# Attention probabilities kept in near and far tiles, and weighed in 12 narrower steps instead of 8 of full width

## The diff under test

The near probabilities of a half go to `near_t` (18 blocks a head, 2 buffers) and the far ones to `far_t` (3 buffers instead of 2), where before both lay in `wt` (24 blocks a head) so that six key blocks had four query blocks side by side. A weigh step now takes either the near or the far blocks of a key: 12 steps a half (6 near, 6 far) of 1 to 4 blocks, where there were 8 of 4. Two of them stand in the same iteration. The blocks of the second half are taken in rising order, the buffers are waited for at other places, END_AT is 40 instead of 46, and the merge's first loads are issued at another iteration and wait for less. The diff, without renamings elsewhere:

```diff
--- before.py
+++ after.py
@@ -153,7 +153,7 @@
 
         batch = (qs_0, ks_0, gs_0, slab_0, q_in, k_in, g_in, slab_in, consts_set)
         project(nc, a, line_d, slab_d, fill, ident, q_d, k_d, far_d, v_d, gate_d, ks_0, consts_set, first_batch)
-        near_0 = keep("wt0", [P, 4, 24, P])
+        near_0 = keep("near_t0", [P, 4, 18, P])
         merge_in = [sem(f"merge_in{k}") for k in range(CHUNKS)]
         merge_w, bias_zero = sem("merge_w"), sem("bias_zero")
         flat = near_0[:].rearrange("p h c n -> p (h c n)")
@@ -453,18 +453,20 @@
 NR = 16
 NH = 2 * NU
 NX = NH * NR
-NEAR_A = (((0, 1), (0, 1), (3, 0, 1), (1, 5, 2)), ((5, 2, 6), (6, 7, 4), (6, 7), (6, 7)))
-NEAR_B = (((2,), (3, 2), (2, 4), (3, 4)), ((3, 4), (3, 5), (5, 4), (5,)))
-FAR = ((((3, 0, 1), (0, 3, 1), (5, 2, 1)), ((5, 0, 2), (4, 0, 2)), ((6, 0, 4),), ((7, 0, 4),)),
-       (((2, 1, 1), (7, 0, 1), (4, 3, 1)), ((3, 2, 2), (2, 2, 2)), ((1, 0, 4),), ((0, 0, 4),)))
+NEAR_A = (((0, 1), (0, 1), (0, 1, 2), (1, 2, 3)), ((4, 5, 6), (4, 5, 6), (4, 5), (5, 6)))
+NEAR_B = (((2,), (2, 3), (3, 4), (5, 4)), ((2, 3), (7, 3), (6, 7), (7,)))
+NEAR_AV = (((1, 0, 4), (2, 0, 4), (0, 0, 3), (3, 1, 3), (4, 2, 2), (5, 3, 1)),
+           ((6, 0, 4), (5, 0, 4), (7, 1, 3), (4, 0, 3), (3, 0, 2), (2, 0, 1)))
+FAR = ((((6, 0, 4),), ((7, 0, 4),), ((5, 0, 3), (3, 0, 1)), ((4, 0, 2), (0, 3, 1))),
+       (((1, 0, 4),), ((0, 0, 4),), ((2, 1, 3), (4, 3, 1)), ((3, 2, 2), (7, 0, 1))))
 NF = 4 * len(FAR[0])
-SPOT = (1, 2, 4, 0, 5, 3)
-AV_KEYS = ((1, 2, 0, 3, 5, 4, 6, 7), (6, 5, 7, 4, 2, 3, 1, 0))
-AV_FAR = (None, None, 0, 0, 1, 1, 2, 3)
-AV_STEP = (0, 2, 4, 6, 8, 10, 12, 14)
-AV_N = len(AV_STEP)
-FREE_AT = {0: 3, 4: 4, 8: 6}
-FAR_AT, AV_AT, RAW_AT, INV_AT, END_AT = 6, 10, 25, 33, 46
+FAR_AV = (((0, 6, 0, 4, 0), (1, 7, 0, 4, 0), (2, 5, 0, 3, 0), (2, 3, 0, 1, 3), (3, 4, 0, 2, 0), (3, 0, 3, 1, 2)),
+          ((0, 1, 0, 4, 0), (1, 0, 0, 4, 0), (2, 2, 1, 3, 0), (2, 4, 3, 1, 3), (3, 3, 2, 2, 0), (3, 7, 0, 1, 2)))
+FAR_READ = (1, 2, 4, 6)
+AV_STEP = (0, 2, 3, 5, 6, 6, 7, 9, 11, 12, 13, 14)
+NEAR_N = len(NEAR_AV[0])
+AV_N = NEAR_N + len(FAR_AV[0])
+FAR_AT, AV_AT, RAW_AT, INV_AT, END_AT = 6, 10, 25, 33, 40
 assert REACH <= 2 * P and NF == NR and AV_N == len(AV_STEP) and AV_STEP[-1] < NR
 
 
@@ -473,26 +475,17 @@
     return SIDE - (i * P - LO)
 
 
-def spot(s, j):
-
-    return SPOT[j] if s == 0 else 5 - SPOT[7 - j]
-
-
-def far_place(half, s, f):
-
-    pieces = FAR[s][f]
-    j, q, n = pieces[0]
-    b = 4 * spot(s, j) + q
-    step = 4 * spot(s, pieces[1][0]) + pieces[1][1] - b
-    if n == 1:
-        return half[:, b:b + step * (len(pieces) - 1) + 1:step, :]
-    return half.rearrange("p (g b) n -> p g (b n)", b=step)[:, b // step:b // step + 2, b % step * P:(b % step + n) * P]
+def place(s, j, c):
+
+    if s == 0:
+        return 4 * j + c if j < 4 else 14 + c if j == 4 else 3
+    return 4 * (j - 4) + c if j >= 4 else 16 + c if j == 3 else 3
 
 
 def attend(nc, a, batch, q_d, k_d, far_d, v_d, gate_d, slab_d, neg_d, rc_d, ot_d, ident, xg_d, acc_d, fill, filled, near_0, first_loads):
 
 
-    NG, NFB = 3, 2
+    NG, NFB = 3, 3
     with ExitStack() as es:
         def sb(name, shape, dt=F32):
@@ -508,7 +501,7 @@
         gbias = [sb(f"gbias{k}", [P, WIDE]) for k in range(NG)]
         tot = [sb(f"tot{k}", [P, N]) for k in range(2)]
         probs = [sb(f"probs{k}", [P, 5 * P]) for k in range(2)]
-        wt = [near_0, sb("wt1", [P, 4, 24, P])]
+        near_t = [near_0, sb("near_t1", [P, 4, 18, P])]
         load_chunk, w_o, b_o, merge_w, bias_zero = first_loads
         far_t = [sb(f"far_t{k}", [P, 4, 512]) for k in range(NFB)]
         negm = [sb(f"negm{k}", [P, NR]) for k in range(2)]
@@ -535,7 +528,7 @@
         block = es.enter_context(nc.Block())
         assert SPARE // RT // FILL * 9 <= NX
 
-        FIRST_LOADS = NX - NR + AV_AT + AV_STEP[-1] + 1
+        FIRST_LOADS = NX - 2 * NR + END_AT - 3
         MORE_LOADS = NX - NR + END_AT - 3
 
         def where(x):
...
@@ -554,8 +547,7 @@
 
         def block_of(x):
 
-            q = x // 4 % 4
-            return q if x // NR % 2 == 0 else 7 - q, x % 4
+            return x // 4 % NI, x % 4
 
         @block.sync
         def _(sp):
@@ -661,7 +653,7 @@
                     sp.dma_start(xg_d[row:row + FILL * RT, :].rearrange("(n p k) e -> p n (k e)", p=P, k=2),
                                  fill[:].rearrange("p (o e) -> p o e", o=1).to_broadcast([P, FILL, 2 * XW])).then_inc(filled, 16)
                 if x == FIRST_LOADS:
-                    sp.wait_ge(weighed, (NH - 1) * AV_N)
+                    sp.wait_ge(weighed, (NH - 2) * AV_N + NEAR_N)
                     load_chunk(sp, 0)
                     sp.dma_start(w_o, a["wo"].rearrange("(c p) n -> p c n", p=P)).then_inc(merge_w, 16)
                     sp.wait_ge(bias_zero, 1)
@@ -705,7 +697,7 @@
                     gated(x)
                 if x >= NR and x % NR == NG:
                     split_neg(x // NR - 1)
-            pool.wait_ge(weighed, (NH - 1) * AV_N)
+            pool.wait_ge(weighed, (NH - 2) * AV_N + NEAR_N)
             pool.memset(b_o, 0.0).then_inc(bias_zero, 1)
 
         @block.tensor
@@ -777,15 +769,18 @@
                     pe.wait_ge(v_in[k], (h // 4 + 1) * 16)
                     if h >= 1:
                         pe.wait_ge(raw_done, h)
-                j = AV_KEYS[s][m]
-                if AV_FAR[m] is not None:
-                    pe.wait_ge(far_exp, h * NF + 4 * AV_FAR[m] + 4)
+                if m < NEAR_N:
+                    j, q, n = NEAR_AV[s][m]
+                    c = place(s, j, q)
+                else:
+                    f, j, q, n, c = FAR_AV[s][m - NEAR_N]
+                    pe.wait_ge(far_exp, h * NF + 4 * f + 4)
                 for hh in range(4):
-                    if m < AV_N - 2:
-                        of = wt[h % 2][:, hh, 4 * spot(s, j):4 * spot(s, j) + 4, :].rearrange("p c n -> p (c n)")
+                    if m < NEAR_N:
+                        of = near_t[h % 2][:, hh, c:c + n, :].rearrange("p c n -> p (c n)")
                     else:
-                        of = far_t[m - AV_N + 2][:, hh, :]
-                    mm = pe.matmul(po[32 * hh:32 * hh + 32, :], vs[k][:, j, 32 * hh:32 * hh + 32], of,
+                        of = far_t[(4 * h + f) % NFB][:, hh, c * P:(c + n) * P]
+                    mm = pe.matmul(po[32 * hh:32 * hh + 32, q * P:(q + n) * P], vs[k][:, j, 32 * hh:32 * hh + 32], of,
                                    start=m == 0, stop=m == AV_N - 1, skip_group_check=True)
                 mm.then_inc(weighed, 1)
 
@@ -808,7 +803,7 @@
         def _(dve):
             def indicate(hh):
                 dve.wait_ge(ind_in, 16)
-                dve.tensor_copy(ks[1][96:128, hh, :], wt[1][96:128, 0, 0:NI, :].rearrange("p c n -> p (c n)")).then_inc(consts_set, 1)
+                dve.tensor_copy(ks[1][96:128, hh, :], near_t[1][96:128, 0, 0:NI, :].rearrange("p c n -> p (c n)")).then_inc(consts_set, 1)
 
             def bias_and_max(x):
                 u, h, r = where(x)
@@ -829,11 +824,11 @@
                 i, hh = block_of(x)
                 s, q = h % 2, i % 4
                 dve.wait_ge(turned_b, x + 1)
-                if r in FREE_AT and h >= 2:
-                    dve.wait_ge(weighed, (h - 2) * AV_N + FREE_AT[r])
-                at = [4 * spot(s, j) + q for j in NEAR_B[s][q]]
+                if r == 0 and h >= 2:
+                    dve.wait_ge(weighed, (h - 2) * AV_N + NEAR_N)
+                at = [place(s, j, q) for j in NEAR_B[s][q]]
                 step = at[1] - at[0] if len(at) > 1 else 1
-                dve.tensor_copy(wt[h % 2][:, hh, at[0]:at[-1] + 1:step, :], pb[:, 0:len(at), :]).then_inc(copied_b, 1)
+                dve.tensor_copy(near_t[h % 2][:, hh, at[0]:at[-1] + 1:step, :], pb[:, 0:len(at), :]).then_inc(copied_b, 1)
 
             def read_neg(h):
                 dve.wait_ge(neg_turned, h + 1)
@@ -879,28 +874,22 @@
 
             def exp_far(h, t):
                 s, f, hh = h % 2, t // 4, t % 4
+                g = 4 * h + f - NFB
                 w = sum(n for _, _, n in FAR[s][f]) * P
-                if t == 0 and h >= 2:
-                    act.wait_ge(weighed, (h - 1) * AV_N)
-                if hh == 0 and f >= 2 and h >= 1:
-                    act.wait_ge(weighed, (h - 1) * AV_N + AV_N - 3 + f)
+                if hh == 0 and g >= 0:
+                    act.wait_ge(weighed, g // 4 * AV_N + NEAR_N + FAR_READ[g % 4])
                 act.wait_ge(far_done, h * NF + t + 1)
-                of = bank(h * NF + t)[:, 0:w]
-                if f >= 2:
-                    act.activation(far_t[f - 2][:, hh, :], of, ACT.Exp).then_inc(far_exp, 1)
-                else:
-                    of = of.rearrange("p (c n) -> p c n", c=len(FAR[s][f]))
-                    act.activation(far_place(wt[h % 2][:, hh], s, f), of, ACT.Exp).then_inc(far_exp, 1)
+                act.activation(far_t[(4 * h + f) % NFB][:, hh, 0:w], bank(h * NF + t)[:, 0:w], ACT.Exp).then_inc(far_exp, 1)
```

(10 more changed lines are left out.)

## The computation

```python
scores = jnp.einsum('bhid,bhjd->bhij', q, k) * scale + gated_bias
attn = jax.nn.softmax(scores, axis=-1)
out = jnp.einsum('bhij,bhjd->bhid', attn, v)
...
x = _layernorm(x + attention(x))
x = _layernorm(x + ffn(x))
```

## Baseline

| | us |
|---|---|
| median of 3 runs | 3463.22 |
| lowest and highest | 3454.35, 3473.37 |
| the profiled execution's own time | 3468.84 |
| its span in the profile | 3467.1 |
| TensorE busy (matmuls) | 3138.9 |
| VectorE busy | 2117.4 |
| ScalarE busy | 2062.1 |
| GpSimd busy | 1292.3 |

### One profiled run, no edit

One profiled execution on the slowest core, in us unless ns is written; L12 is line 12 of the kernel. 1 busy time (PEld: TensorE's weight loads), 2 busy tenths in 40 slices (PEclk: granted clock), 3 DMA queues, 4 the chain that ended last, 5 costly groups with the idle time before them and its releaser, 6 DMA issues. The chain is left out here.

```text
span 3467.1 us, 58261 instructions
## 1 busy us (share of the span) xinstructions
PE 3138.9 (91%) x18920; PEld 2063.5 (60%) x18920; DVE 2117.4 (61%) x5230; ACT 2062.1 (59%) x4107; POOL 1292.3 (37%) x1772
## 2 busy tenths in 40 slices
PE   7968999999999999999999968562999999999992
PEld 4644555545555455554555537451888888888881
DVE  6868999988998899998989847452111111111116
ACT  4547999989999899998999952010332323232321
POOL 3435444444444444444444411434222222232321
PEclk9998999999999999999999988665999999999996
DMA  7882324333232433324233324423566666566656
GB/s 234 284 281 70 81 65 88 73 91 80 69 80 69 94 74 80 80 68 91 68 86 77 69 77 160 142 70 132 176 209 195 216 196 219 189 209 202 213 190 217
DMA packets 286770, 464.87 MB, mean 134 GB/s; under 512 B 58482, under 2 KB 195316, under 8 KB 267794
## 3 DMA queue, kind: packets, MB, share of 16 engines
q1 hardware_dynamic: 250002, 409.69, 40.4%
q0 software_dynamic: 25728, 34.82, 4.7%
q10 hardware_dynamic: 10752, 16.78, 1.3%
HBM read 316.25 MB, written 144.45 MB: 133 GB/s over the span
## 5 line engine op out<-in xcount | busy, mean ns | idle before, releaser
L824 DVE CUSTOM_DVE_ANT_0 tot<-sc,gbias 128x1024 f32<-128x1024 f32 x1024 | 1239.4, 1210 | 30.5 <-POOL gbias L685 30.2
L685 POOL TENSOR_SCALAR gbias<-slab_a,gs 128x484 f32<-128x484 f32 x1024 | 687.2, 672 | 872.4 <-DVE negm L824 848.9
L878 ACT ACTIVATE probs<-tot,negm 128x640 f32<-128x640 f32 (+2 forms) x1024 | 767.2, 749 | 44.8 <-DVE negm L824 36.3
L1434 ACT ACTIVATE f_hid<-f_ph,f_w_up 128x256 f32<-128x256 f32 (+1 forms) x584 | 268.6, 460 | 679.6 <-PE f_ph L1393 674.6
L727 PE MATMUL sc<-ks,qs 120*128 120x512 bf16 x2048 | 616.1, 382 | 41.7 <-PEq L188 23.0
L836 DVE COPY wt<-pb 128x256 f32<-128x256 f32 (+1 forms) x1024 | 397.8, 388 | 172.4 <-PE pb L748 172.0
L1393 PE MATMUL f_ph<-f_xt,f_w_up 128*128 128x256 f32 (+1 forms) x2336 | 488.2, 367 | 10.4 <-DMA f_w_up<-in_w_up 9.6
L1405 PE MATMUL f_py<-f_w_down,f_hid 128*128 128x256 f32 x2176 | 481.6, 379 | 0.0
L903 ACT ACTIVATE wt<-pa 128x256 f32<-128x256 f32 (+1 forms) x1024 | 447.7, 437 | 44.0 <-PE pa L739 30.4
L739 PEld LDWEIGHTS pa<-ident,probs 128*128 128x128 f32 x2560 | 330.2, 141 | 228.1 <-issue 98.7
L1393 PEld LDWEIGHTS f_ph<-f_xt,f_w_up 128*128 128x128 f32 x2336 | 422.3, 192 | 68.0 <-DMA f_w_up<-in_w_up 13.8
(11 more groups left out here) (186 smaller groups left out, 2965.9 us busy)
## 6 DMA issues: line engine op xcount, KB each, us to landing
f_w_down<-in_w_down SPq DMA_DIRECT2D x73, 1152.0 KB, 5.3
f_w_up<-in_w_up SPq DMA_DIRECT2D x73, 1028.0 KB, 7.7
xg_d<-fill SPq DMA_DIRECT2D x113, 260.0 KB, 2.8
ks<-k_d SPq DMA_DIRECT2D x192, 128.0 KB, 4.9
qs<-q_d SPq DMA_DIRECT2D x384, 64.0 KB
v_d<-vt SPq DMA_DIRECT2D x16, 1024.0 KB, 6.2
vs<-v_d SPq DMA_DIRECT2D x32, 512.0 KB, 6.8
rcb<-rc_d SPq DMA_DIRECT2D x64, 256.0 KB
```

The lines of the kernel that those rows point to most:

```text
L685: pool.tensor_scalar(gbias[x % NG][:, SIDE:SIDE + BAND], slab[:, hh, :], gs[u % 2][:, i, hh:hh + 1], 1.0, ALU.mult, ALU.mult).then_inc(gbi ...
L824: dve.tensor_tensor_reduce(tot[x % 2][:], sc[:, x % 2, :], gbias[x % NG][:, w:w + N], -1.0, 3.0e38, ALU.add, ALU.min, negm[h % 2][:, c:c + ...
L878: act.activation(probs[x % 2][:, 0:hi - lo], tot[x % 2][:, lo:hi], ACT.Exp, bias=negm[h % 2][:, c:c + 1], scale=-1.0).then_inc(near_done, 1)
```

## Measured

Run time went up by 2.9%.

| | before | after |
|---|---|---|
| median of 8 runs, us | 3464.28 | 3563.65 |
| lowest and highest | 3454.35, 3473.37 | 3557.86, 3572.74 |
| ratio, with 95% interval | | 1.0288 [1.0272, 1.0305] |
| span of the profiled execution | 3467.1 | 3557.3 |

The change costs 99 us, 2.9%, three times the forecast of 33 and outside the range. All of it lies in attention: the first turn of the maxima (TensorE's `pb<-ident,negm`, once a half) starts at 297 us in both traces, the 64th at 2025.24 before and at 2118.77 after. Behind that point the trace after is 3.3 us shorter than the one before.

The account below looks back on a forecast made before the run. The prediction took TensorE to limit attention, busy 396.34 of 400 us at the full granted clock. Added steps +54, smoothing -19 and drain and merge loads -2 summed to +33, so 3496 us, range 3464 to 3525.

Parts of the forecast that it names:

- a shorter drain: End of attention: drain at iteration 40 for 46, with earlier loads of the merge, gives perhaps 2 us.
- The fixed cost of the added steps: Attention on TensorE: about 0.21 us fixed per step, four more steps in each of 64 halves, +54 us.
- The smoothing: Attention: fewer iterations without a step where TensorE waits for ScalarE; about 0.3 us a half, 19 us in all.
- The prediction's way to a faster kernel: Attention: half the fixed cost hidden (+27 us), even spread -38, drain 2, so 3450 us; chance of over 0.5% faster 0.08.
- The prediction's forecast for TensorE's own part: Attention on TensorE: +54 us for added steps less 19 for smoothing, without the drain's 2.

## Looking back

### Why the prediction was wrong

**The main cause was priced at 2 us, with the wrong sign.** The prediction read the earlier normalisation (the multiply by the reciprocals of the softmax sums, in iteration 40 instead of 46) only as a shorter drain. It is the largest part of the loss of 99 us: with the multiply alone put back to iteration 46 the changed kernel took 3507.1 us instead of 3563.65, 56 us less, and with it alone moved to iteration 40 the kernel before took 3618.57 us, 156 us more. The reciprocals make a round trip through memory. Iteration 40 asks for them 7 iterations after they were taken, 11.4 to 12.5 us; iteration 46 asks after 22 us. Where they came late they had taken 12 to 16 us. In 21 halves ahead of the drain VectorE waited for them, up to 3.55 us at a time and 32.1 us in all; the maxima of the next row then came late, and TensorE idled behind them. The step that failed was to look at the iteration number as an order of work only, and not as a time limit for a DMA. The drain did get shorter, by 3.3 us in the traces, but with iteration 46 it was no longer, so the iteration number did not make that either.

**Lateness is shown, not only argued.** With the reciprocals taken three iterations earlier and nothing else edited, the waits for them vanished and the kernel took 3527.12 us, 37 us less. That is a lower bound, as VectorE then waited 12 times, 8.0 us in all, for the sums that it inverts. The edit also took the store of the reciprocals out from behind the transfers of the maxima on the same queue, where it had stood 3.8 us. The rest of the 56 us fits where the multiply falls in the half: in iteration 40 halves without any wait took 28.3 us, in iteration 46 they took 28.3 and 27.8 by turns. That in iteration 40 it overlaps GpSimd's multiply more often, and takes 0.92 us on average instead of 0.78, is measured; that this is the whole of it is not shown.

**A long stall costs more than its length.** In one half VectorE waited 2.29 us and the half became 3.4 us longer: TensorE's idle stretch was followed by one of 3.6 us at a mean granted clock of 0.57, in which a far matmul took 0.61 us instead of 0.39 and a weigh step 1.44 instead of 1.00. All 7 waits of 2.29 us or more in the changed kernel were followed by such a fall, and none of the 14 up to 1.68 us was. Of the halves away from a load of a new `slab`, the five with a long wait grew by 0.8 to 2.0 us more than VectorE had waited, the others by no more than it had waited. The length alone doesn't decide it: in the kernel before with the multiply in iteration 40 the clock fell after one wait of 1.5 us and not after one of 2.9. The prediction had no such term, as it foresaw no stall.

**The fixed cost of the added steps was right in kind, wrong in its unit.** The prediction took 0.21 us for each of four more steps. The trace shows 0.14 us behind the narrow matmuls and 0.09 or 0.10 ahead of them, about the same sum, but once for each visit: steps of 2 and 1 blocks in one iteration took 0.79 us, the same as one step of 3. There are 11 iterations with steps after the change and 8 before, so three visits more. Put into 8 iterations, the same 12 steps made the kernel 36 us faster, and 25 us faster where the stalls had been taken out first. The Trainium skill, page "TensorEngine Tiling (Array Packing)", section "Key Properties", says that a change of the tiling mode, not of the tile alone, drains TensorE; the trace agrees, with 0.14 us on the way out of four 32-column groups, and none between steps that stay in them.

**The smoothing was nearly lost to the earlier multiply.** The prediction credited 0.3 us a half, 19 us in all, for fewer iterations in which TensorE waits for ScalarE ahead of the far matmul. In undisturbed halves these waits came to 0.50 us before the change, over eight iterations (five of them had none, so the 0.15 us that the prediction read was not typical), and to 0.46 after it, over five: 0.04 us saved. With the multiply in iteration 46 they were 0.14 us in five iterations and 0.50 in eight, so 0.36 saved, about what was credited. But the three added visits cost 0.09 us each on the way in and 0.14 on the way out, 0.69 us a half, and the spread never paid. The prediction's way to a faster kernel also counted four iterations relieved, where the change relieves three (eight to five).

**What stays open.** With both causes undone, the 12 steps in 8 iterations and the multiply in iteration 46, the kernel took 3483.42 us, and 3478.51 us with the old order of blocks as well, still 0.4% above the kernel before. Left in it are the near and far tiles, three far buffers, the assignment of blocks to groups, and steps of unequal width (one iteration holds 6 blocks, 1.43 us on TensorE). In that last variant the way from the far matmul to the next scores and the way from there to the transposes each took 0.12 us a half longer than before; which of the four does it was not tried.

The prediction's forecast for TensorE's own part looks right in size: without the earlier normalisation the change costs 44 us, against 35 forecast for it. That is partly luck. The steps and the smoothing, which the 35 stood for, make 25 of the 44; the other 19 come from parts of the change that the prediction put at nothing. The miss is the other 56.

### What to carry to other kernels

When a change moves an iteration number at which an engine consumes something that went through a DMA, turn the number into microseconds and compare it with the round trips in the trace, with the slowest of them and not the median: here seven iterations of 1.7 us against 12 to 16. The trace of the kernel before held the warning: it issued the load 5.7 to 8.5 us after the reciprocals, and other loads on that queue took 5 to 7 us more to land.

```profile
1008.92 0.23 DVE L848 RECIPROCAL rsum<-sums 128x16 f32<-128x16 f32 x1
1014.59 0.58 SPq L617 DMA_DIRECT2D rcb<-rc_d  x1
```
```profile
ks<-k_d SPq DMA_DIRECT2D x192, 128.0 KB, 4.9
vs<-v_d SPq DMA_DIRECT2D x32, 512.0 KB, 6.8
```

Count as well what a transfer stands behind on its queue: here the store waited 3.8 us behind another pair of transfers, and with the reciprocals taken three iterations earlier it stood behind nothing, and the load was issued 2.0 us after them. Where narrow, column-packed matmuls stand among full-width ones, count the changes between the two, and put narrow ones side by side. And an in-order engine at 90% that waits two microseconds for a small transfer stops everything that feeds on it.

### What the runs showed of the hardware

- The clock of TensorE fell after a short idle stretch: busy 0.79 of 3.00 us, then 3.6 us at a mean of 0.57, then 1.00 again. It did so after all 7 waits of 2.29 to 3.55 us in the changed kernel and after none of the 14 up to 1.68 us. The kernel before with late reciprocals ran attention at a granted clock of 0.97 to 0.99, for 1.00.
- Eight weigh matmuls over four 32-column groups take 0.215 us for each block of 128 columns plus 0.14 us, at one block (0.36 us) as at six (1.43 us).
- A VectorE multiply with two SBUF inputs, 128x512 float32, took 0.68 us beside an idle GpSimd and 0.86 beside one that ran for its first 0.33 us.
